# Attention scores in four quarters over two banks, V of the second half behind Q and K, and stashed MLP products two to a sub-tile

## The chip, the cores and the metric

The kernel runs on all 8 cores of one Trainium2 chip. Each core takes 16 of the 128 graphs and needs nothing from the others. The metric is the device time of the slowest core in microseconds (us). Five engines of a core matter here: TensorE (PE, with its weight loads PEld), VectorE (DVE), ScalarE (ACT), GpSimd (POOL) and SyncE (SP), which issues the transfers.

## What is computed

One layer of a graph transformer on 128 graphs of 64 nodes with 512 features, 8 heads of 64, in fp32. Cut to what matters:

```python
nx = layernorm(x, ln1_g, ln1_b)
q, k, v = nx @ Wq + bq, nx @ Wk + bk, nx @ Wv + bv          # split into 8 heads of 64
scores = einsum('bqhd,bkhd->bhqk', q, k) / sqrt(64)
attn = softmax(where(adj_mask, scores, -1e9))
x = x + einsum('bhqk,bkhd->bqhd', attn, v) @ Wo + bo
nx = layernorm(x, ln2_g, ln2_b)
out = x + gelu(nx @ W1 + b1) @ W2 + b2                       # 512 -> 2048 -> 512
```

## The kernel before

A core's 1024 rows (16 graphs of 64 nodes) are two tiles of 512 rows, and a tile is four sub-tiles of 128 rows, which is two graphs. Sub-tiles are numbered n = 0 to 7. Large products are made of three fp32r products each (`three`: high times low, high times high, low times high part), so a "unit" of 128 x 512 outputs over 512 inputs is twelve TensorE products.

Stages on TensorE:
- The first layernorm, and V, Q and K of tile 0: twelve units. The transposes of tile 1 go between the K units.
- Then the twelve units of tile 1 (`unit(1, j)`, in the sequence of `ORDER[1]`) are laid between the attention steps of sub-tiles 0 to 3. One sub-tile's attention is `scores(n)`, `transpose_probs(n)`, `attend(n)`, `project_out(n)`. Behind it `turn(8 + n)` transposes the second layernorm of that sub-tile (norms are numbered m = 0 to 7 for the first layernorm, 8 to 15 for the second).
- Attention of sub-tiles 4 to 7 is laid between the first eight products of MLP1 of tile 0 (`hidden(0)` to `hidden(7)`), whose results ScalarE puts aside (`stash`), since the table of its exponential is in use. Once the last exponential is done, `gelu_stashed` runs over them.
- Then `down` (MLP2) and `hidden` alternate to the end, for both tiles.

Around a sub-tile's attention stands a chain over three engines. VectorE: `apply_mask(n)` reads the scores from PSUM, `shift(n)` takes off the row maximum (a reduction and a subtraction), then ScalarE `exps(n)`, then VectorE `divide(n)`, TensorE `transpose_probs(n)`, ScalarE `out_pT(n)`, TensorE `attend(n)`, ScalarE `out_o(n)` (two copies, one per graph), VectorE `lo_o(n)`, TensorE `project_out(n)`, VectorE `residual(n)`. In the first half VectorE then does the second layernorm (`row_stats`, `mean_and_variance`, `centre`, with GpSimd's `norm_power` before `normalise`), all in one queue.

Each engine takes its instructions in the order in which they are written here, and waits on semaphores with constants; there is no planner. So the sequences written in the four engine functions set what waits for what. PSUM has eight banks: two for units (`ps_unit`), one each for transposes (`ps_zT`), scores (`ps_s`), transposed probabilities (`ps_pT`) and the output projection (`ps_x1`), two for attention outputs (`ps_o`). In `scores` a product of head parity e reads row half e of the array and writes partition half e, so two of the four quarters are used; `attend` uses all four.

Of the kernel before, what the change touches and what calls it, by code (L numbers as in the profile page):

```python
# [21 lines left out]
ALU = mybir.AluOpType  # L22
# [4 lines left out]
P = 128  # L27
GRAPHS, NODES, DIM, FF, HEADS = 128 // NCORES, 64, 512, 2048, 8
DH = DIM // HEADS
KC = DIM // P  # L30
# [10 lines left out]
ORDER = [list(range(UNITS)), [u for u in range(UNITS) if u != SL - 1] + [SL - 1]]  # L41
# [13 lines left out]
def build_program():  # L55
# [26 lines left out]
    with ctx:  # L82
# [68 lines left out]
        def bank(name, shape):  # L151
# [8 lines left out]
        ps_zT_other = ps_x1[:, :].rearrange("p (c t) -> p c t", c=KC)  # L160
        ps_acc = [ps_s[:, :, :, :].rearrange("p a b c -> p (a b c)"), ps_pT[:, :, :].rearrange("p a b -> p (a b)"),
                  ps_o[0][:, :], ps_o[1][:, :]]
# [89 lines left out]
        def turned(m):  # L252

            return ps_zT_other if m % 2 and not SUBS <= m < SUBS + SL else ps_zT[:, :, :]
# [78 lines left out]
        def _(pool):  # L333
# [60 lines left out]
            for t in range(SL - 1):  # L394
                add_bv(SL + t)
            norm_power(SUBS)
            norm_power(SUBS + 1)
            norm_power(SUBS + 2)
            norm_power(SUBS + 3)
# [4 lines left out]
            add_bv(SUBS - 1)  # L404
# [17 lines left out]
        def _(act):  # L422
# [102 lines left out]
            out_unit(1, 2)  # L525
            out_unit(1, 3)
            out_pT(0)
            out_o(0)
            exps(1)
            out_unit(1, Q0)  # L530
# [7 lines left out]
            out_pT(SL - 1)  # L538
            cut_hi(W1_CHUNK)
            cut_hi(W1_CHUNK + 1)  # L540
            out_o(SL - 1)
            out_unit(1, UNITS - 3)
            cut_hi(W1_CHUNK + 2)
            cut_hi(W1_CHUNK + 3)
            out_zT(SUBS + SL - 2)
            out_unit(1, UNITS - 2)
# [3 lines left out]
            exps(SL)  # L550
            stash(0)
            stash(1)
            for k in range(KC):
                cut_hi(W1_CHUNK + KC + k)
            stash(2)
            for t in range(SL):
                n = SL + t
                out_pT(n)
                if t == SL - 1:

                    gelu_stashed(0)
                    gelu_stashed(1)
                out_o(n)
                if t < SL - 1:
                    exps(n + 1)
                stash(t + 3)
                if t < SL - 1:
                    for c in range(4):
                        k = W1_CHUNK + 2 * KC + 4 * t + c
                        if k < W2_CHUNK + 2:  # L570
                            cut_hi(k)
            stash(STASH - 1)
# [15 lines left out]
        def _(dve):  # L588
# [53 lines left out]
            def apply_mask(n):  # L642

                dve.wait_ge(s_done, n + 1)
                m = mask[:, GS * n:GS * (n + 1), :].rearrange("p (a g) k -> p a g k", a=1)\
                    .to_broadcast([P, HP, GS, NODES])
                dve.tensor_tensor(probs[:, :, :, :], ps_s[:, :, :, :], m, ALU.min).then_inc(masked, 1)
# [24 lines left out]
            def residual(n):  # L672

                dve.wait_ge(o_done, n + 1)
                dve.wait_ge(bo_added, n + 1)
                dve.tensor_tensor(rows[:, n, :], ps_x1[:, :], rows[:, n, :], ALU.add).then_inc(x1_ready, 1)
# [78 lines left out]
            lo_zT(SUBS + SL - 1)  # L755
            apply_mask(SL)
            shift(SL)
            divide(SL)
# [38 lines left out]
        def _(pe):  # L797
# [96 lines left out]
            def attend(n):  # L894

                i, t = n // SL, n % SL
                pe.wait_ge(v_ready, SL * (i + 1))
                pe.wait_ge(pT_ready, n + 1)
                if n:
                    pe.wait_ge(oT_ready, n)  # L900
                for hp in range(HP):
                    for d in range(2):
                        for g in range(GS):
                            e = (g + d) % 2
                            part = slice(g * NODES, (g + 1) * NODES)
                            head = 2 * hp + e
                            ins = pe.matmul(ps_o[g][e * DH:(e + 1) * DH, hp * NODES:(hp + 1) * NODES],
                                            v[i][part, t, head * DH:(head + 1) * DH],
                                            probsT[part, hp, e * NODES:(e + 1) * NODES], start=True, stop=True)
                ins.then_inc(pv_done, 1)  # L910

            def project_out(n):
                pe.wait_ge(oT_ready, n + 1)
                if n:
                    pe.wait_ge(x1_ready, n)
                for c in range(KC):
                    if n == 0:
                        await_weight(pe, O_CHUNK + c)
                    ins = three(ps_x1[:, :], oT_hi[:, c, :], oT_lo[:, c, :], wo[0][:, c, :], wo[1][:, c, :],
# [67 lines left out]
            for u in range(1, SL):  # L987
                unit(1, u)
            transpose_probs(0)
            scores(1)  # L990
            attend(0)
            unit(1, Q0)
            project_out(0)
            for n in range(1, SL - 1):
                transpose_probs(n)
                unit(1, Q0 + 2 * n - 1)
                scores(n + 1)
                attend(n)
                unit(1, Q0 + 2 * n)
# [13 lines left out]
            for t in range(SL):  # L1013
# [46 lines left out]
```

## Time and profile before

| | |
|---|---|
| median of 3 runs | 311.32 us (311.12 to 311.38) |
| the profiled execution | 310.26 us |
| its span, slowest core (core 5) | 308.7 us (all cores 306.7 to 308.7) |
| granted TensorE clock, core 5 | 0.998 of full speed |
| busy: DVE / ACT / POOL | 47% / 30% / 35% |
| DMA, mean over the span | 60 GB/s |

The span is the time from the first to the last instruction of a core; what lies around it, 1.56 us, belongs to the execution as a whole. Shares are means over all stages. A matmul's row shows its length from start to modelled end, which overlaps the next one's, so the time that a run of products takes is read from start to start.

### The profile page before, as it was taken

To read this page: it belongs to the slowest core of one execution; us is meant where nothing else is said; L and a number is where in the kernel's file an instruction comes from. 1 tells how busy PE (TensorE), PEld (TensorE's weight loads), DVE (VectorE), ACT (ScalarE), POOL (GpSimd) and SP (SyncE) were. 2 spreads that over 40 slices of the span, in tenths; PEclk is the share of its full clock that TensorE was granted. 3 is DMA by queue.
4 is the path that set the end of the run, shared out by engine and by line. 5 is a ranking of instruction groups with operands and counts; after the bars stand their busy time and mean duration, and the time that the engine had idled before them with its cause. 6 is when DMAs were issued, how large, how long until landed. Compare 5 with 4: busy or idle time off the path is not lost.

```text
span 308.7 us, 5062 instructions; the slowest of 8 cores (306.7 to 308.7 us)
## 1 busy us (share of the span) xinstructions
PE 299.6 (97%) x1782; PEld 243.2 (79%) x1782; DVE 145.7 (47%) x244; ACT 93.0 (30%) x163; POOL 106.6 (35%) x94
## 2 busy tenths in 40 slices
PE   7999999999999999999999999999999999999993
PEld 4777888878886787777888888888888888888882
DVE  3867712467665646663697425453522212121123
ACT  2355254233335246555931131210010010101100
POOL 1618785961101736696399124500000000000000
PEclk9999999999999999999999999999999999999999
DMA  6999600000500590052550000000210000000003
GB/s 170 310 273 182 107 1 2 0 2 2 137 2 0 105 315 28 2 128 63 131 159 0 0 2 1 0 1 2 86 51 2 0 0 0 2 0 0 2 0 138
DMA packets 10014, 18.57 MB, mean 60 GB/s; under 512 B 1026, under 2 KB 1154, under 8 KB 9988
## 3 DMA queue, kind: packets, MB, share of 16 engines
q1 hardware_dynamic: 9984, 18.23, 22.4%
q8 instruction: 15, 0.25, 0.3%
q14 instruction: 11, 0.09, 0.1%
q10 hardware_dynamic: 4, 0.00, 0.0%
HBM read 16.14 MB, written 2.10 MB: 59 GB/s over the span
## 4 chain that ended last, share of the span: by engine, by line
PE 92%; DMA 2%; issue 2%; POOL 1%; SPq 1%; ACT 1%; DVE 0%; ACTq 0%; DVEq 0%; POOLq 0%
PE ps_unit L800 16%; PE ps_unit L802 15%; PE ps_unit L801 15%; PE ps_o L802 5%; PE ps_o L800 5%; PE ps_o L801 5%; PE ps_x L800 3%; PE ps_s L882 3%; PE ps_unit L854 3%; PE ps_x L802 2%; PE ps_x L801 2%; PE ps_s L802 2%; PE ps_s L801 2%; PE ps_s L800 2%; PE ps_pT L800 2%; PE ps_pT L802 2%
## 5 line engine op out<-in xcount | busy, mean ns | idle before, releaser
L689 DVE CAST h_hi<-h 128x512 fp32r<-128x512 f32 x32 | 16.4, 514 | 86.1 <-PE ps_o L802 86.0
L350 POOL TENSOR_TENSOR w_lo<-w_raw,w_hi 128x512 fp32r<-128x512 f32 x32 | 43.3, 1375 | 27.9 <-ACT w_hi L427 27.9
L800 PE MATMUL ps_unit<-yT_lo,w_hi 128*128 128x512 f32 x128 | 50.5, 394 | 0.1
L801 PE MATMUL ps_unit<-yT_hi,w_hi 128*128 128x512 f32 x128 | 49.9, 390 | 0.0
L802 PE MATMUL ps_unit<-yT_hi,w_lo 128*128 128x512 f32 x128 | 49.9, 390 | 0.0
L487 ACT ACTIVATE h<-ps_unit,cols_sb 128x512 f32<-128x512 f32 x24 | 16.5, 687 | 110.3 <-PE ps_unit L802 105.6
L344 POOL TENSOR_TENSOR rstd<-var_eps,neg_half 128x1 f32<-128x1 f32 x16 | 11.4, 716 | 51.1 <-DVE var_eps L602 51.0
L800 PEld LDWEIGHTS ps_unit<-yT_lo,w_hi 128*128 128x128 f32 x128 | 24.0, 188 | 5.3 <-issue 0.2
L802 PEld LDWEIGHTS ps_unit<-yT_hi,w_lo 128*128 128x128 f32 x128 | 24.0, 188 | 5.1
L801 PEld LDWEIGHTS ps_unit<-yT_hi,w_hi 128*128 128x128 f32 x128 | 24.0, 188 | 4.9
L691 DVE TENSOR_TENSOR h_lo<-h,h_hi 128x512 fp32r<-128x512 f32 x32 | 24.9, 777 | 3.3
L800 PE MATMUL ps_o<-w_lo,h_hi 128*128 128x512 f32 x64 | 24.9, 390 | 0.0
L802 PE MATMUL ps_o<-w_hi,h_lo 128*128 128x512 f32 x64 | 24.9, 389 | 0.0
L801 PE MATMUL ps_o<-w_hi,h_hi 128*128 128x512 f32 x64 | 24.9, 389 | 0.0
L427 ACT ACTIVATE w_hi<-w_raw 128x512 fp32r<-128x512 f32 x32 | 18.7, 621 | 0.0
L800 PEld LDWEIGHTS ps_o<-w_lo,h_hi 128*128 128x128 f32 x64 | 12.0, 188 | 2.5
L802 PEld LDWEIGHTS ps_o<-w_hi,h_lo 128*128 128x128 f32 x64 | 12.0, 188 | 2.5
L801 PEld LDWEIGHTS ps_o<-w_hi,h_hi 128*128 128x128 f32 x64 | 12.0, 188 | 2.5
L800 PE MATMUL ps_x<-wo_lo,oT_hi 128*128 128x512 f32 x32 | 13.0, 408 | 1.0 <-DVE oT_lo L667 0.9
L800 PE MATMUL ps_unit<-zT_lo,wk_hi 128*128 128x512 f32 x32 | 13.3, 415 | 0.0
L800 PE MATMUL ps_unit<-zT_lo,wq_hi 128*128 128x512 f32 x32 | 12.9, 403 | 0.3 <-POOL wq_lo L350 0.3
L595 DVE BATCH_NORM_STATS2 stats<-rows 128x6 f32<-128x512 f32 x16 | 11.0, 690 | 4.2 <-DMA rows<-x 3.8
(118 smaller groups left out, 573.1 us busy)
## 6 DMA issues: line engine op xcount, KB each, us to landing
w_raw<-W SPq DMA_DIRECT2D x16, 256.0 KB, 5.0
w_raw<-W SPq DMA_DIRECT2D x4, 1024.0 KB, 7.1
rows<-x SPq DMA_DIRECT2D x8, 256.0 KB, 8.3
out<-rows SPq DMA_DIRECT2D x8, 256.0 KB, 2.3
wv_raw<-Wv SPq DMA_DIRECT2D x4, 256.0 KB, 6.0
wq_raw<-Wq SPq DMA_DIRECT2D x4, 256.0 KB, 7.6
wk_raw<-Wk SPq DMA_DIRECT2D x4, 256.0 KB, 8.4
wo_raw<-Wo SPq DMA_DIRECT2D x1, 1024.0 KB, 15.3
```

The lines of the kernel that those rows point to most:

```text
L344: pool.tensor_tensor(rstd[:, m, :], var_eps[:, m, :], neg_half[:, :], ALU.pow).then_inc(rstd_ready, 1)
L350: pool.tensor_tensor(lo, raw, hi.bitcast(FP32), ALU.subtract).then_inc(w_ready_pool, 1)
L427: act.activation(hi, raw, ACT.Copy).then_inc(w_hi_ready, 1)
L487: act.activation(h[:, q % RING, :], ps_unit[q % 2][:, :], ACT.Gelu, bias=b1_col[:, q % FC:q % FC + 1])\
L595: dve.bn_stats(stats[:, m, :], rows[:, m % SUBS, :]).then_inc(stats_ready, 1)
L689: dve.tensor_copy(h_hi[:, q % 2, :], h[:, q % RING, :]).then_inc(h_hi_ready, 1)
L691: dve.tensor_tensor(h_lo[:, q % 2, :], h[:, q % RING, :], h_hi[:, q % 2, :].bitcast(FP32), ALU.subtract)\
L800: pe.matmul(ps, lhs_hi, rhs_lo, start=start, stop=False)
L801: pe.matmul(ps, lhs_hi, rhs_hi, start=False, stop=False)
L802: return pe.matmul(ps, lhs_lo, rhs_hi, start=False, stop=stop)
L854: ins = pe.matmul(ps_unit[t % 2][:, :], (zT_hi, zT_lo)[lhs][0][:, c, own], wv[rhs][:, c, :], start=k == 0, stop=k == len(products) - 1)
L882: ins = pe.matmul(ps_s[part, hp, g, :], qT[i][part, hp, tokens], kT[i][part, hp, tokens], start=True, stop=True)
```

## The change

Scores: the tile `ps_s` goes, and `ps_pair` takes two banks, one per graph of the sub-tile. Products of graph 0 write partition half e, those of graph 1 the other half, so that four products in a row go through four different quarters. `attend` picks its operands accordingly, and `apply_mask` reads both banks with a 4-dimensional pattern. The second bank of `ps_pair` also takes the output projection of sub-tiles 0 to 3, and `ps_zT` that of sub-tiles 4 to 7, so `scores` gets a wait on `x1_ready` and `project_out` one on `masked`.

Order of units: tile 1 computes V for its first sub-tile, then Q and K, then the other three V units; GpSimd adds V's bias accordingly.

Order of steps: `scores(n + 1)` stands ahead of a unit that used to be ahead of it, and in the second half two hidden products stand in each sub-tile (before, three stood ahead of sub-tile 4 and one or two in each).

Order of units and banks:

```diff
-ORDER = [list(range(UNITS)), [u for u in range(UNITS) if u != SL - 1] + [SL - 1]]
+ORDER = [list(range(UNITS)), [0] + list(range(SL, UNITS)) + list(range(1, SL))]
...
-        ps_s = bank("ps_s", [P, HP, GS, NODES])
...
-        ps_x1 = bank("ps_x1", [P, DIM])
...
+        ps_pair = bank("ps_pair", [P, GS, DIM])
+        ps_s = ps_pair[:, :, 0:HP * NODES].rearrange("p g (h k) -> p g h k", k=NODES)
+        ps_x1 = [ps_pair[:, 1, :], ps_zT[:, :, :].rearrange("p c t -> p (c t)")]
```

ScalarE:

```diff
-            for n in range(1, SL - 1):
+            for n in range(1, SL):
                 out_pT(n)
-                out_unit(1, Q0 + 2 * n - 1)
-                out_o(n)
-                exps(n + 1)
-                out_unit(1, Q0 + 2 * n)
-                out_zT(SUBS + n - 1)
+                if n < SL - 1:
+                    exps(n + 1)
+                    out_unit(1, 3 + 2 * n)
+                    out_o(n)
+                    out_unit(1, 4 + 2 * n)
+                    out_zT(SUBS + n - 1)
...
+            exps(SL)
             out_zT(SUBS + SL - 1)
             out_unit(1, UNITS - 1)
...
+                stash(2 * t)
                 if t == SL - 1:
                     gelu_stashed(0)
                     gelu_stashed(1)
                 out_o(n)
```

VectorE:

```diff
-            lo_zT(SUBS + SL - 1)
             apply_mask(SL)
             shift(SL)
+            lo_zT(SUBS + SL - 1)
             divide(SL)
...
```

TensorE, `scores` first, then the main sequence:

```diff
                 if n:
                     pe.wait_ge(masked, n)
-                for g in range(GS):
-                    tokens = slice((GS * t + g) * NODES, (GS * t + g + 1) * NODES)
-                    for hp in range(HP):
+                if n > 1:
+                    pe.wait_ge(x1_ready, SL if n >= SL else n - 1)
+                for hp in range(HP):
+                    for g in range(GS):
+                        tokens = slice((GS * t + g) * NODES, (GS * t + g + 1) * NODES)
                         for e in range(2):
                             part = slice(e * DH, (e + 1) * DH)
-                            ins = pe.matmul(ps_s[part, hp, g, :], qT[i][part, hp, tokens], kT[i][part, hp, tokens],
-                                            start=True, stop=True)
+                            out_part = slice((e ^ g) * NODES, ((e ^ g) + 1) * NODES)
+                            ins = pe.matmul(ps_s[out_part, g, hp, :], qT[i][part, hp, tokens],
+                                            kT[i][part, hp, tokens], start=True, stop=True)
...
-            for u in range(1, SL):
-                unit(1, u)
-            transpose_probs(0)
-            scores(1)
+            for j in range(1, SL):
+                unit(1, j, between=(lambda: (transpose_probs(0), scores(1))) if j == SL - 1 else None)
             attend(0)
-            unit(1, Q0)
+            unit(1, SL)
             project_out(0)
             for n in range(1, SL - 1):
                 transpose_probs(n)
-                unit(1, Q0 + 2 * n - 1)
                 scores(n + 1)
+                unit(1, 3 + 2 * n)
                 attend(n)
-                unit(1, Q0 + 2 * n)
+                unit(1, 4 + 2 * n)
                 project_out(n)
                 turn(SUBS + n - 1)
             transpose_probs(SL - 1)
             unit(1, UNITS - 3, between=lambda: attend(SL - 1))
             project_out(SL - 1)
             turn(SUBS + SL - 2)
+            scores(SL)
             unit(1, UNITS - 2)
             unit(1, UNITS - 1, between=lambda: turn(SUBS + SL - 1), before_chunk=KC - 1)
 
-            scores(SL)
             hidden(0)
-            hidden(1)
-            hidden(2)
-            for t in range(SL):
+            transpose_probs(SL)
+            scores(SL + 1)
+            hidden(1, between=lambda: attend(SL))
+            project_out(SL)
+            for t in range(1, SL):
                 n = SL + t
                 transpose_probs(n)
                 if t < SL - 1:
                     scores(n + 1)
-                else:
-                    hidden(t + 3)
+                hidden(2 * t)
                 attend(n)
-                hidden(t + 3 + t // (SL - 1))
+                hidden(2 * t + 1)
                 project_out(n)
```

Three places in the engines' queues, as the instructions stand there. The first is ScalarE in sub-tile 1, from `out_pT(1)` (probsT) on: oT_hi are the two copies of `out_o(1)`, probs is `exps(2)`, qT1 and kT1 are copies of units. Before:

```order
L461 ACTIVATE probsT_72<-ps_pT 128x512
L448 ACTIVATE qT1_60<-ps_unit1,cols_sb 128x512
L467 ACTIVATE oT_hi_77<-ps_o0 128x4x64
L467 ACTIVATE oT_hi_77<-ps_o1 128x4x64
L457 ACTIVATE probs_71<-probs_71 128x512
L448 ACTIVATE qT1_60<-ps_unit0,cols_sb 128x512
```

The same place on ScalarE in the changed kernel:

```order
L463 ACTIVATE probsT_72<-ps_pT 128x512
L459 ACTIVATE probs_71<-probs_71 128x512
L454 ACTIVATE kT1_62<-ps_unit1,cols_sb 128x512
L469 ACTIVATE oT_hi_77<-ps_o0 128x4x64
L469 ACTIVATE oT_hi_77<-ps_o1 128x4x64
L454 ACTIVATE kT1_62<-ps_unit0,cols_sb 128x512
```

`exps(2)` moved from behind `out_o(1)` to ahead of it and of the copy of a unit; sub-tile 2 has the same.

The second is VectorE at the end of the first half: z is `normalise(11)`, yT_lo is `lo_zT(11)`, the probs rows are `apply_mask(4)`, `shift(4)` and `divide(4)`. Before:

```order
L624 SCALAR_TENSOR_TENSOR z_66<-z_66,rstd,b_row_68 128x512
L630 TENSOR_TENSOR yT_lo_92<-ps_zT,yT_hi_91 128x4x128
L647 TENSOR_TENSOR probs_71<-ps_s,mask_73 128x512
L651 TENSOR_REDUCE rowmax<-probs_71 128x8
L653 TENSOR_TENSOR probs_71<-probs_71,rowmax 128x512
```

The same place on VectorE in the changed kernel:

```order
L632 SCALAR_TENSOR_TENSOR z_66<-z_66,rstd,b_row_68 128x512
L655 TENSOR_TENSOR probs_71<-ps_pair,mask_73 128x2x4x64
L660 TENSOR_REDUCE rowmax<-probs_71 128x8
L662 TENSOR_TENSOR probs_71<-probs_71,rowmax 128x512
L638 TENSOR_TENSOR yT_lo_92<-ps_zT,yT_hi_91 128x4x128
```

`lo_zT(11)` moved behind the three instructions of mask and shift; on ScalarE `exps(4)` stands ahead of `out_zT(11)` in the same way.

The third is ScalarE in the last sub-tile, from `out_pT(7)` on: h from h is the pair of `gelu_stashed`, h from ps_unit is `stash`. Before:

```order
L461 ACTIVATE probsT_72<-ps_pT 128x512
L481 ACTIVATE h_93<-h_93 128x512 x2
L467 ACTIVATE oT_hi_77<-ps_o0 128x4x64
L467 ACTIVATE oT_hi_77<-ps_o1 128x4x64
L476 ACTIVATE h_93<-ps_unit0,cols_sb 128x512
```

The same place on ScalarE in the changed kernel:

```order
L463 ACTIVATE probsT_72<-ps_pT 128x512
L478 ACTIVATE h_93<-ps_unit0,cols_sb 128x512
L483 ACTIVATE h_93<-h_93 128x512 x2
L469 ACTIVATE oT_hi_77<-ps_o0 128x4x64
L469 ACTIVATE oT_hi_77<-ps_o1 128x4x64
```

`stash(6)`, which stood behind `out_o(7)`, now stands ahead of the two gelus and of `out_o(7)`.

## Rows read from the trace of the kernel before

**Rows 1.** The page, part 1: busy time, share of the span, instructions.

```profile
PE 299.6 (97%) x1782; PEld 243.2 (79%) x1782; DVE 145.7 (47%) x244; ACT 93.0 (30%) x163; POOL 106.6 (35%) x94
```

**Rows 2.** Groups of instructions by form, TensorE: count, then busy us, mean ns.

```profile
L882 PE MATMUL ps_s<-kT,qT 64*64 64x64 f32 x256 | 9.2, 221 | 0.0
L907 PE MATMUL ps_o<-probsT,v 64*64 64x64 f32 x256 | 5.6, 223 | 0.0
```

**Rows 3.** Timeline of TensorE, first half: start us, length us, instruction, [idle before].

```profile
66.80 0.47 PE L800 MATMUL ps_x<-wo_lo,oT_hi 128*128 128x512 f32 x1 [0.24 <-DVE oT_lo L667]
...
77.39 0.47 PE L800 MATMUL ps_x<-wo_lo,oT_hi 128*128 128x512 f32 x1
...
88.38 0.47 PE L800 MATMUL ps_x<-wo_lo,oT_hi 128*128 128x512 f32 x1
...
96.52 0.47 PE L800 MATMUL ps_x<-wo_lo,oT_hi 128*128 128x512 f32 x1 [0.70 <-DVE oT_lo L667]
...
107.46 0.47 PE L800 MATMUL ps_unit<-yT_lo,w_hi 128*128 128x512 f32 x1
...
115.73 0.60 PE L891 MATMUL ps_pT<-ident,probs 128*128 128x128 f32 x4
```

**Rows 4.** Timeline of VectorE, sub-tile 1 and the next residual.

```profile
69.97 0.69 DVE L676 TENSOR_TENSOR rows<-ps_x,rows 128x512 f32<-128x512 f32 x1 [1.47 <-PE ps_x L802]
...
74.19 0.69 DVE L647 TENSOR_TENSOR probs<-ps_s,mask 128x512 f32<-128x512 f32 x1
...
75.78 0.69 DVE L653 TENSOR_TENSOR probs<-probs,rowmax 128x512 f32<-128x512 f32 x1
76.39 0.75 DVE L667 TENSOR_TENSOR oT_lo<-ps_o,oT_hi 128x256 fp32r<-128x256 f32 x2
...
80.91 0.69 DVE L676 TENSOR_TENSOR rows<-ps_x,rows 128x512 f32<-128x512 f32 x1 [1.82 <-PE ps_x L802]
```

**Rows 5.** Timeline of VectorE, end of the first half.

```profile
99.70 0.69 DVE L676 TENSOR_TENSOR rows<-ps_x,rows 128x512 f32<-128x512 f32 x1 [3.44 <-PE ps_x L802]
...
103.03 1.70 DVE L624 SCALAR_TENSOR_TENSOR z<-z,rstd,b_row 128x512 f32<-128x512 f32 x1
106.41 0.69 DVE L630 TENSOR_TENSOR yT_lo<-ps_zT,yT_hi 128x512 fp32r<-128x512 f32 x1 [1.68 <-ACT yT_hi L437]
...
109.09 1.05 DVE L653 TENSOR_TENSOR probs<-probs,rowmax 128x512 f32<-128x512 f32 x1
```

**Rows 6.** Timeline of ScalarE, the same stretch.

```profile
105.71 0.60 ACT L437 ACTIVATE yT_hi<-ps_zT 128x512 fp32r<-128x512 f32 x1 [2.19 <-PE ps_zT L868]
```

**Rows 7.** Timeline of TensorE, second half.

```profile
126.07 0.50 PE L800 MATMUL ps_unit<-yT_lo,w_hi 128*128 128x512 f32 x1
...
129.12 0.47 PE L800 MATMUL ps_x<-wo_lo,oT_hi 128*128 128x512 f32 x1
...
140.00 0.60 PE L891 MATMUL ps_pT<-ident,probs 128*128 128x128 f32 x4
140.35 0.48 PE L800 MATMUL ps_unit<-yT_lo,w_hi 128*128 128x512 f32 x1
...
143.30 0.69 PE L907 MATMUL ps_o<-probsT,v 64*64 64x64 f32 x32
143.92 0.50 PE L800 MATMUL ps_unit<-yT_lo,w_hi 128*128 128x512 f32 x1
...
146.78 0.39 PE L800 MATMUL ps_x<-wo_lo,oT_hi 128*128 128x512 f32 x1
```

**Rows 8.** Timeline of ScalarE, last sub-tile.

```profile
141.31 1.28 ACT L481 ACT_TABLE_LOAD   x1
142.60 1.15 ACT L481 ACTIVATE h<-h 128x512 f32<-128x512 f32 x2
144.12 0.66 ACT L467 ACTIVATE oT_hi<-ps_o 128x256 fp32r<-128x256 f32 x2 [0.36 <-PE ps_o L907]
```

**Rows 9.** Timeline of VectorE, last sub-tile.

```profile
144.60 0.76 DVE L667 TENSOR_TENSOR oT_lo<-ps_o,oT_hi 128x256 fp32r<-128x256 f32 x2 [3.58 <-ACT oT_hi L467]
```

More of the change, by code:

```diff
@@ L252, in turned @@
         def turned(m):
-            return ps_zT_other if m % 2 and not SUBS <= m < SUBS + SL else ps_zT[:, :, :]
+            if m % 2 == 0 or SUBS <= m < SUBS + SL:
+                return ps_zT[:, :, :]
+            return ps_pT[:, :, :] if m < SUBS else ps_pair[:, 1, :].rearrange("p (c t) -> p c t", c=KC)
         def transposed_rows(m):
@@ L393, in _ @@
                 add_bo(n)
-            for t in range(SL - 1):
-                add_bv(SL + t)
+            add_bv(SL)
             norm_power(SUBS)
@@ L403, in _ @@
             cut_lo(W1_CHUNK + 3)
-            add_bv(SUBS - 1)
+            add_bv(SL + 2)
+            add_bv(SL + 3)
             for k in range(W1_CHUNK + KC, W1_CHUNK + FC):
@@ L525, in _ @@
             out_unit(1, 2)
+            out_pT(0)
             out_unit(1, 3)
-            out_pT(0)
             out_o(0)
             exps(1)
-            out_unit(1, Q0)
-            for n in range(1, SL - 1):
+            out_unit(1, 4)
+            for n in range(1, SL):
                 out_pT(n)
-                out_unit(1, Q0 + 2 * n - 1)
-                out_o(n)
-                exps(n + 1)
-                out_unit(1, Q0 + 2 * n)
-                out_zT(SUBS + n - 1)
[L538 to L546, printed above, removed]
+                if n < SL - 1:
[4 more added lines that the diff above has]
+                    out_zT(SUBS + n - 1)
+                else:
+                    cut_hi(W1_CHUNK)
+                    cut_hi(W1_CHUNK + 1)
+                    out_o(n)
+                    out_unit(1, UNITS - 3)
+                    cut_hi(W1_CHUNK + 2)
+                    cut_hi(W1_CHUNK + 3)
+                    out_zT(SUBS + n - 1)
+                    out_unit(1, UNITS - 2)
+            exps(SL)
             out_zT(SUBS + SL - 1)
             out_unit(1, UNITS - 1)
-            exps(SL)
             stash(0)
+            out_pT(SL)
+            out_o(SL)
+            exps(SL + 1)
+            cut_hi(W1_CHUNK + KC)
+            cut_hi(W1_CHUNK + KC + 1)
             stash(1)
-            for k in range(KC):
-                cut_hi(W1_CHUNK + KC + k)
-            stash(2)
-            for t in range(SL):
+            cut_hi(W1_CHUNK + KC + 2)
+            cut_hi(W1_CHUNK + KC + 3)
+            for t in range(1, SL):
                 n = SL + t
                 out_pT(n)
+                if t < SL - 1:
+                    exps(n + 1)
+                stash(2 * t)
                 if t == SL - 1:
@@ L563, in _ @@
                 out_o(n)
[L564 to L572, printed above, removed]
+                if t == SL - 1:
+                    cut_hi(W2_CHUNK)
+                    cut_hi(W2_CHUNK + 1)
+                else:
+                    for c in range(KC):
+                        cut_hi(W1_CHUNK + KC * (t + 1) + c)
+                stash(2 * t + 1)
             for q in range(2, STASH):
@@ L644, in apply_mask @@
                 dve.wait_ge(s_done, n + 1)
-                m = mask[:, GS * n:GS * (n + 1), :].rearrange("p (a g) k -> p a g k", a=1)\
-                    .to_broadcast([P, HP, GS, NODES])
-                dve.tensor_tensor(probs[:, :, :, :], ps_s[:, :, :, :], m, ALU.min).then_inc(masked, 1)
+                m = mask[:, GS * n:GS * (n + 1), :].rearrange("p g (a k) -> p g a k", a=1)\
+                    .to_broadcast([P, GS, HP, NODES])
+                dve.tensor_tensor(probs[:, :, :, :].rearrange("p h g k -> p g h k"), ps_s, m, ALU.min)\
+                   .then_inc(masked, 1)
             def shift(n):
@@ L675, in residual @@
                 dve.wait_ge(bo_added, n + 1)
-                dve.tensor_tensor(rows[:, n, :], ps_x1[:, :], rows[:, n, :], ALU.add).then_inc(x1_ready, 1)
+                dve.tensor_tensor(rows[:, n, :], ps_x1[n // SL], rows[:, n, :], ALU.add).then_inc(x1_ready, 1)
             def cut_h(q):
@@ L913, in project_out @@
                 pe.wait_ge(oT_ready, n + 1)
+                if n < SL - 1:
+                    pe.wait_ge(masked, n + 2)
                 if n:
@@ L918, in project_out @@
                         await_weight(pe, O_CHUNK + c)
-                    ins = three(ps_x1[:, :], oT_hi[:, c, :], oT_lo[:, c, :], wo[0][:, c, :], wo[1][:, c, :],
+                    ins = three(ps_x1[n // SL], oT_hi[:, c, :], oT_lo[:, c, :], wo[0][:, c, :], wo[1][:, c, :],
                                 c == 0, c == KC - 1)
@@ L1005, in _ @@
             turn(SUBS + SL - 2)
+            scores(SL)
             unit(1, UNITS - 2)
             unit(1, UNITS - 1, between=lambda: turn(SUBS + SL - 1), before_chunk=KC - 1)
-            scores(SL)
             hidden(0)
-            hidden(1)
-            hidden(2)
-            for t in range(SL):
+            transpose_probs(SL)
+            scores(SL + 1)
+            hidden(1, between=lambda: attend(SL))
+            project_out(SL)
+            for t in range(1, SL):
                 n = SL + t
```

13 lines of the change are left out of this document (6 added, 7 removed).

## The prediction

> **What bounds the kernel now.** I read the page first. TensorE is busy for 299.6 of the 308.7 us span [rows 1], so the end is set by TensorE's own work and by the few places where it waits. Busy time can't show both, since a matmul's modelled tail covers short waits. So I went next to the list of groups by form for the two kinds of small products, then to the timelines of TensorE, VectorE and ScalarE in the attention stage, 50 to 150 us, the only stretch that the change reorders. Behind it the order stays as it is.
>
> In [rows 3] the reader is to see the starts of project_out for the four sub-tiles of the first half (66.80, 77.39, 88.38, 96.52) and of hidden(0) (107.46). The steps are 10.59, 10.99, 8.14 and 10.94 us. Two of these starts have idle time put down to oT_lo on VectorE (0.24 and 0.70 us). The second has none shown, but it isn't free either: in [rows 4] residual(0) starts at 69.97, the mask at 74.19, the second half of shift at 75.78 and lo_o(1) at 76.39, and project_out(1) follows 1.00 later, at 77.39. TensorE and the chain VectorE residual, normalise, mask, shift, lo_o come in together there. So work taken from TensorE in this stretch is worth nothing unless that chain gets shorter too. In the second half (sub-tiles 4 to 7) there is no normalise in the chain, and TensorE's own work rules.
>
> **The profiled execution** took 310.26 us, of which 308.7 are span and 1.56 lie around it. It is 1.06 us under the median of the runs shown, 311.32. I work out a difference on that execution and add it to the median.
>
> **Scores on four quarters.** A call of scores is busy 9.2/8 = 1.15 us, a call of attend 5.6/8 = 0.70 us, with the same 32 records in each [rows 2]. The new scores go through the quarters in attend's order, so I take attend's 0.70: 0.46 less per call. The bounds are 0 (they stay at 1.15) and 0.46.
>
> One thing differs from attend: attend gives each row half of the array its own bank, the new scores give each graph its own bank, so two row halves write one bank. In [rows 2] the old scores already do that, and records of 221 ns mean pass at 36 ns each, so they overlap.
>
> The Trainium skill (TensorEngine Tiling (Array Packing), Gotcha 1: PSUM Pressure) says that different row tiles cannot access the same PSUM bank simultaneously. By that rule the two products of one graph would go one after the other and nothing would be won; the sum by it is the second rival below. The overlap in the old scores speaks against it, but that the old calls are slower than attend could also be its trace.
>
> **Splits.** Scores and attend used to stand side by side in five sub-tiles and are now parted by a unit or hidden product in six places. Twelve products take 36 to 8.27 us, so 2.76 per twelve (115.73 - 107.46) [rows 3]. With attend behind them they take 2.95, and after it 2.86 [rows 7]. So a further block of small products costs between 0 and 0.29 us. I take 0.2.
>
> **Up to project_out(0).** Two calls of scores: -0.92. The idle 0.24 ahead of it goes, as scores(1) and with it lo_o(0) move half a unit forward; with the pipeline's gap I take -0.3. One split: +0.2. Sum -1.0 (bounds -1.2 without the split's price, -0.1 if scores gain nothing).
>
> **Sub-tiles 1 and 2: a new queue on ScalarE.** ScalarE now has exps(n+1) and a copy of a unit ahead of out_o(n), where it had out_o(n) first. exps(n+1) waits for the end of shift(n+1) on VectorE, and lo_o(n) is the next thing on VectorE behind that shift. So VectorE, which went from shift straight to lo_o, must now wait until ScalarE has done exps, the copy and out_o. Counted from residual(n-1): mask +4.22, second half of shift +5.81, its end +6.50 (0.69) [rows 4]; a hop of 0.10 between engines, as 105.71 + 0.60 to 106.41 shows [rows 5, 6]; exps 0.53 and the copy 0.57, the pace at which ScalarE starts such work (two in 1.15, of which 0.62 is the last one's length) [rows 8]; out_o to lo_o 0.48 [rows 8, 9]; lo_o to project_out 1.00 [rows 3, 4]. That is 9.18 where it was 77.39 - 69.97 = 7.42. residual(0) starts 3.17 behind project_out(0), so the step becomes 12.35.
>
> TensorE is not in time to be the later one. scores(2) waits for residual(0) (3.17 + 0.69 + 0.25 = 4.11), then 0.6, 2.95, 0.62 and 2.86 make 11.1. So about 1.2 us of waiting appears ahead of project_out(1). Its wait in scores, and the four-quarter gain of this call, are swallowed by it.
>
> First step +1.76 (12.35 - 10.59). Second step by the same chain 12.35 - 10.99 = +1.36; but residual(1) came 3.52 behind its project_out, not 3.17 [rows 3, 4], and no row says why. If that stays, +1.71. The third step keeps its order on ScalarE (no exps there), so 8.14 stays.
>
> **The end of the first half.** scores(4) now stands two units earlier. On VectorE mask(4) and shift(4) stand ahead of lo_zT(11), and on ScalarE exps(4) ahead of out_zT(11), on which hidden(0) waits. Counted from residual(3) at 99.70: normalise(11) ends at 104.73, +5.03 [rows 5]; mask +5.12; second half of shift +6.71 by the 1.59 of [rows 4]; 1.05 long, as in the row at 109.09 [rows 5], +7.76; hop 0.10 and exps 0.53, +8.39; out_zT 0.60 and hop, +9.09; lo_zT 0.69 and 0.25 to TensorE, +10.03. residual(3) is 3.18 behind project_out(3), so hidden(0) comes 13.21 behind it where it was 10.94: +2.27. TensorE would be ready at 4.12 + 0.6 + 24 products at 0.23 + 0.35 = 10.6, so it stands for some 2.5 us. Bounds: +1.9 with a shift of 0.69, +2.5 with one of 1.3.
>
> **The second half.** Three calls of scores (5 to 7): -1.38. scores(4) lies in the wait before. The 0.19 by which twelve products ahead of project_out(4) to (6) last longer than in the last sub-tile (126.07 to 129.12 against 143.92 to 146.78) [rows 7] go, three times: -0.57, as a hidden product more stands between. Three splits: +0.6. In the last sub-tile ScalarE now has stash(6), which waits for hidden(6), ahead of the table load and the two gelus, and out_o(7) behind them. Counted from transpose_probs (140.00): hidden(6) ends +3.30, stash 0.26 later lasts 0.57, table load 1.28, two gelus 1.06 [rows 8], out_o to lo_o 0.48, to project_out 1.00: +7.95 where it was 6.78 [rows 7]. So +1.17; 0 if the table is loaded while stash waits and the gelus hide, which nothing in the order suggests. Sum -0.2 (bounds -1.35 and +1.2).
>
> **Costed at nothing.** The other banks of the transposes; the 4-dimensional mask, by the 0.69 of each mask row; the bias of V, hidden as attend(4) needs one tile of it; the earlier W1 loads.
>
> **Sum.** -1.0 + 1.76 + 1.36 + 0 + 2.27 - 0.2 = +4.2, and +4.55 with the late residual. I take +4.4, in the middle: 311.32 + 4.4 = 315.7 us.
>
> **Rivals.**
> - TensorE's work decides after all and the new waits are covered. For it: it is busy 97% of the span, and steps 1 and 2 are ties. Against it: ScalarE takes its work in the written order in every timeline. Eight calls at -0.46 and six splits at +0.2 give -2.5: 308.8. It decides if the three waits on VectorE and ScalarE together add less than 2.5 us. 6%.
> - The quarters don't overlap beyond two, so scores stay at 1.15. Then +0.9 up to project_out(0) and +1.4 in the second half come on top: +6.7, 318.0. 12%.
> - Only one of the two mechanisms bites: exps comes sooner than I count in sub-tiles 1 and 2, but hidden(0) still waits: +4.4 - 3.1 = +1.3, 312.6; the other way round +2.1, 313.4. 11%.
> - The waits and the gains cancel: no step above slower by more than its bounds' best end, 311.3. 4%.
>
> That leaves 67% for the forecast, whose own range is 315.0 to 316.6. For 8 in 10 I reach to 313.2 below and 317.8 above. About 0.2%, 0.6 us, is what a measurement of this kernel can tell from no change: faster by more 7%, within it 5%, slower by more 88%.
>
> **What would show it.** In the profile after: scores at about 0.70 per call; project_out(1) and (2) with over 1 us of wait on oT_lo, steps of about 12.3; VectorE idle ahead of lo_o(1) and (2) with out_o as releaser; hidden(0) with a wait of over 2 us on the last lo_zT, some 13.2 behind project_out(3); about 1.2 us ahead of project_out(7). It is wrong if steps 1 and 2 stay at 10.6 and 11, if hidden(0) has no wait, or if scores stay at 1.15.

## The result and the profile after

The changed kernel takes 317.22 us (median; 317.07 to 317.26) against 311.35 us of the kernel before beside it. The ratio is 1.0188 with a 95% interval of 1.0168 to 1.0208: slower by 5.9 us. One of the four executions (337.06 us, four cores at a granted clock of 0.88 to 0.96) is left out of the range and the ratio, as such executions are left out of the ratios below. The forecast was 315.7 with a range of 313.2 to 317.8. The time lies in that range, but above the likeliest case's own range of 315.0 to 316.6, so one term is missing or too small.

The profiled execution took 317.26 us, with a span of 315.7 on core 4 (before: 310.26 and 308.7). The page: the span, part 1 (busy, share, instructions) and the granted clock in 40 slices.

```profile
span 315.7 us, 5071 instructions; the slowest of 8 cores (314.1 to 315.7 us)
...
PE 298.8 (95%) x1782; PEld 240.5 (76%) x1782; DVE 148.7 (47%) x244; ACT 92.0 (29%) x163; POOL 108.6 (34%) x94
...
PEclk9999999999999979999999999999999999999999
```

TensorE's busy time fell by 0.8 us against [rows 1] while the span grew by 7.0: TensorE stands longer. One slice has a lowered clock; the prediction counts nothing for that.

The groups by form show the four quarters at work (count, busy us, mean ns, idle before):

```profile
L919 PE MATMUL ps_o<-probsT,v 64*64 64x64 f32 x256 | 5.6, 224 | 0.0
L894 PE MATMUL ps_pair<-kT,qT 64*64 64x64 f32 x256 | 5.6, 224 | 1.7 <-DVE rows L685 1.7
```

Scores cost 5.6/8 = 0.70 us per call where they cost 1.15 [rows 2], exactly attend's pace.

The timeline of TensorE after (start, length, instruction, idle before): the first Q unit, project_out(0) to (3), hidden(0), project_out(7), and what lies between.

```profile
25.44 0.39 PE L809 MATMUL ps_unit<-zT_lo,wq_hi 128*128 128x512 f32 x1
...
66.31 0.39 PE L809 MATMUL ps_pair<-wo_lo,oT_hi 128*128 128x512 f32 x1
...
70.21 0.69 PE L894 MATMUL ps_pair<-kT,qT 64*64 64x64 f32 x32 [0.58 <-DVE rows L685]
...
78.49 0.47 PE L809 MATMUL ps_pair<-wo_lo,oT_hi 128*128 128x512 f32 x1 [1.05 <-DVE oT_lo L676]
...
91.09 0.47 PE L809 MATMUL ps_pair<-wo_lo,oT_hi 128*128 128x512 f32 x1 [1.00 <-DVE oT_lo L676]
...
99.24 0.47 PE L809 MATMUL ps_pair<-wo_lo,oT_hi 128*128 128x512 f32 x1 [0.70 <-DVE oT_lo L676]
...
112.74 0.47 PE L809 MATMUL ps_unit<-yT_lo,w_hi 128*128 128x512 f32 x1 [2.64 <-DVE yT_lo L638]
...
114.02 0.63 PE L810 MATMUL ps_unit<-yT_hi,w_hi 128*128 128x512 f32 x1
114.44 0.63 PE L811 MATMUL ps_unit<-yT_hi,w_lo 128*128 128x512 f32 x1
...
117.16 0.60 PE L903 MATMUL ps_pT<-ident,probs 128*128 128x128 f32 x4
...
145.76 0.60 PE L903 MATMUL ps_pT<-ident,probs 128*128 128x128 f32 x4
...
153.77 0.47 PE L809 MATMUL ps_zT<-wo_lo,oT_hi 128*128 128x512 f32 x1 [1.06 <-DVE oT_lo L676]
```

The first Q unit in before, for comparison:

```profile
24.79 0.39 PE L800 MATMUL ps_unit<-zT_lo,wq_hi 128*128 128x512 f32 x1
```

Against [rows 3, 7] the steps are 12.18 (was 10.59), 12.60 (10.99), 8.15 (8.14) and 13.50 (10.94), and from hidden(0) to project_out(7) 41.03 (39.32). With the stretch from the first Q unit of tile 0 to project_out(0), read from the starts in both traces (40.87, was 42.01), the changed stretch gives -1.14 + 1.59 + 1.61 + 0.01 + 2.56 + 1.71 = +6.3. The rest of the 7.0 lies ahead of the reordered stretch: the first Q unit starts 0.65 later on this core than on the core shown before. From core to core and run to run it starts anywhere from 23.5 to 27.3 us. Whether the change has a part in these 0.65 is not shown: the mean over eight cores is 24.4 in before, 25.2 in after and 24.6 to 25.6 in the runs below. The later part, from project_out(7) to the start of TensorE's last product, takes 156.87 (156.79).

VectorE after, sub-tile 1 and the end of the first half:

```profile
69.37 0.69 DVE L685 TENSOR_TENSOR rows<-ps_pair,rows 128x512 f32<-128x512 f32 x1 [2.65 <-PE ps_pair L811]
...
73.42 0.68 DVE L655 TENSOR_TENSOR probs<-ps_pair,mask 128x512 f32<-128x512 f32 x1
...
75.00 0.69 DVE L662 TENSOR_TENSOR probs<-probs,rowmax 128x512 f32<-128x512 f32 x1
77.37 0.76 DVE L676 TENSOR_TENSOR oT_lo<-ps_o,oT_hi 128x256 fp32r<-128x256 f32 x2 [1.68 <-ACT oT_hi L469]
...
82.04 0.69 DVE L685 TENSOR_TENSOR rows<-ps_pair,rows 128x512 f32<-128x512 f32 x1 [2.22 <-PE ps_pair L811]
...
102.42 0.69 DVE L685 TENSOR_TENSOR rows<-ps_pair,rows 128x512 f32<-128x512 f32 x1 [3.44 <-PE ps_pair L811]
...
107.36 0.68 DVE L655 TENSOR_TENSOR probs<-ps_pair,mask 128x512 f32<-128x512 f32 x1
...
108.93 1.45 DVE L662 TENSOR_TENSOR probs<-probs,rowmax 128x512 f32<-128x512 f32 x1
111.69 0.69 DVE L638 TENSOR_TENSOR yT_lo<-ps_zT,yT_hi 128x512 fp32r<-128x512 f32 x1 [1.31 <-ACT yT_hi L439]
```

GpSimd at the end of the first half:

```profile
105.60 5.90 POOL L351 TENSOR_TENSOR w_lo<-w_raw,w_hi 128x512 fp32r<-128x512 f32 x4
```

ScalarE after, the same two places and the last sub-tile:

```profile
75.79 0.63 ACT L459 ACTIVATE probs<-probs 128x512 f32<-128x512 f32 x1 [5.46 <-DVE probs L662]
76.32 0.67 ACT L454 ACTIVATE kT<-ps_unit,cols_sb 128x512 f32<-128x512 f32 x1
76.89 0.65 ACT L469 ACTIVATE oT_hi<-ps_o 128x256 fp32r<-128x256 f32 x2
...
110.47 0.63 ACT L459 ACTIVATE probs<-probs 128x512 f32<-128x512 f32 x1 [2.86 <-DVE probs L662]
111.01 0.58 ACT L439 ACTIVATE yT_hi<-ps_zT 128x512 fp32r<-128x512 f32 x1
...
149.23 0.69 ACT L478 ACTIVATE h<-ps_unit,cols_sb 128x512 f32<-128x512 f32 x1 [2.17 <-PE ps_unit L811]
149.94 1.28 ACT L483 ACT_TABLE_LOAD   x1
151.23 1.15 ACT L483 ACTIVATE h<-h 128x512 f32<-128x512 f32 x2
152.29 0.64 ACT L469 ACTIVATE oT_hi<-ps_o 128x256 fp32r<-128x256 f32 x2
```

Read the two together. VectorE's shift ends at 75.69, and instead of lo_o at once [rows 4] there are 1.68 us of idle time that ends with out_o on ScalarE. ScalarE spends that time on exps (75.79) and the copy (76.32), which now stand ahead of out_o (76.89); the 5.46 us of idle time ahead of exps show that it had nothing else to do. The same shape returns at 110.47 (exps ahead of out_zT) and at 149.23 (stash, table load and gelus ahead of out_o).

The clock in windows of after (us, then busy us of TensorE, its weight loads, VectorE, ScalarE and GpSimd, then the granted clock, DMA share, GB/s):

```profile
108.00:112.00 4.00, 2.10 (x12) 1.41 (x10) 2.48 (x4) 1.53 (x3) 4.00 (x4) 1.00 0.10 10
112.00:116.00 4.00, 3.26 (x9) 2.62 (x10) 2.32 (x4) 0.08 (x1) 1.98 (x2) 0.67 0.99 206
116.00:120.00 4.00, 4.00 (x50) 2.91 (x53) 1.38 (x2) 1.18 (x2) 0.00 (x0) 0.90 0.99 305
```

TensorE stands 2.64 us, starts hidden(0) at 112.74, and some 0.6 us later its clock falls from 2.4 to 1.2 GHz: products that start every 0.23 us start every 0.42 (114.02, 114.44). Hidden(0) takes 4.42 to the next phase (117.16 - 112.74). Core 2 is the one core on which the clock held:

```profile
core 2: 314.1 us, clock 0.999
...
core 4: 315.7 us, clock 0.993
```

On core 2 the first to twelfth start of hidden(0) lie 2.58 us apart (3.7 to 4.2 on the seven others), and hidden(0) to project_out(7) takes 39.36, not 40.8 to 41.0.

### The profile page after: what moved, and what is told of

Same layout as the page of the kernel before. It is cut to its first block, busy times and chain, and to the rows that moved or that the text cites. A ratio compares the mean times of both kernels' runs of the same rounds, so it can differ in the third digit from the quotient of the medians.

```text
span 315.7 us, 5071 instructions; the slowest of 8 cores (314.1 to 315.7 us)
## 1 busy us (share of the span) xinstructions
PE 298.8 (95%) x1782; PEld 240.5 (76%) x1782; DVE 148.7 (47%) x244; ACT 92.0 (29%) x163; POOL 108.6 (34%) x94
## 4 chain that ended last, share of the span: by engine, by line
PE 82%; DVE 5%; issue 4%; ACT 2%; DMA 2%; POOL 2%; SPq 1%; DVEq 0%; ACTq 0%; POOLq 0%
PE ps_unit L809 14%; PE ps_unit L811 13%; PE ps_unit L810 13%; PE ps_o L810 5%; PE ps_o L809 5%; PE ps_o L811 5%; PE ps_pair L809 4%; PE ps_pair L811 3%; PE ps_pair L810 3%; PE ps_unit L863 3%; PE ps_pT L809 2%; PE ps_pT L810 2%; PE ps_pT L811 2%; DMA wv_raw<-Wv 2%; PE ps_zT L809 1%
## 5 line engine op out<-in xcount | busy, mean ns | idle before, releaser
L698 DVE CAST h_hi<-h 128x512 fp32r<-128x512 f32 x32 | 18.2, 567 | 84.6 <-PE ps_o L811 84.6
L351 POOL TENSOR_TENSOR w_lo<-w_raw,w_hi 128x512 fp32r<-128x512 f32 x32 | 46.1, 1465 | 33.8 <-ACT w_hi L429 33.8
L809 PE MATMUL ps_unit<-yT_lo,w_hi 128*128 128x512 f32 x128 | 51.5, 402 | 2.6 <-DVE yT_lo L638 2.6
L811 PEld LDWEIGHTS ps_unit<-yT_hi,w_lo 128*128 128x128 f32 x128 | 24.4, 191 | 5.3
L700 DVE TENSOR_TENSOR h_lo<-h,h_hi 128x512 fp32r<-128x512 f32 x32 | 25.8, 805 | 3.3
L809 PE MATMUL ps_pair<-w_lo,h_hi 128*128 128x512 f32 x32 | 12.8, 401 | 0.0
```

Source lines behind the costliest of these rows:

```text
L351: pool.tensor_tensor(lo, raw, hi.bitcast(FP32), ALU.subtract).then_inc(w_ready_pool, 1)
L698: dve.tensor_copy(h_hi[:, q % 2, :], h[:, q % RING, :]).then_inc(h_hi_ready, 1)
L700: dve.tensor_tensor(h_lo[:, q % 2, :], h[:, q % RING, :], h_hi[:, q % 2, :].bitcast(FP32), ALU.subtract)\
L809: pe.matmul(ps, lhs_hi, rhs_lo, start=start, stop=False)
L811: return pe.matmul(ps, lhs_lo, rhs_hi, start=False, stop=stop)
```

## The experiments

The theory after the result: the loss is four places where an engine that works in written order has something else ahead of what TensorE waits for (sub-tiles 1 and 2, hidden(0), the last sub-tile), plus a lowered clock that follows the longest of these waits. The rivals: the moved scores and the parted blocks cost TensorE the time themselves, or the four quarters do. Where steps are given below, they are starts of TensorE read from all eight cores of a run; except where the clock differs between cores, these agree within 0.1 us.

**e1_exps_behind: ScalarE's order in sub-tiles 1 and 2.**

```diff
-                    exps(n + 1)
                     out_unit(1, 3 + 2 * n)
                     out_o(n)
+                    exps(n + 1)
```

> The changed kernel with one edit on ScalarE: in sub-tiles 1 and 2 exps(n+1) stands behind out_o(n) again. Theory (exps ahead of out_o makes lo_o wait): the waits ahead of project_out(1) and (2) go and TensorE's own sequence becomes the bound, 10.97 us (2.73 + 1.17 + 0.63 + 2.97 + 0.63 + 2.86) for the first step where it was 12.18, and 11.44 for the second where it was 12.60. Sum -2.4 us: 314.8 us, steps about 11.0 and 11.4. Rival 1 (the steps are long because scores waits for residual on the shared bank): the steps stay at 12.2 and 12.6, 317.2 us. Rival 2 (the chain of before alone sets the step): steps of 10.6 and 11.0, 314.0 us.

Measured: 316.0 us, ratio 1.0136 (1.0113 to 1.0159). The steps are 10.97 and 11.33 instead of 12.18 and 12.60: 2.4 us back. All else stays: 13.5 to hidden(0), the lowered clock on seven of eight cores. The waits of TensorE (in total, times, longest) tell what is late next:

```profile
PE ps_pair L894 <- DVE rows L685: 1.7, 3, 0.6
...
PE ps_pair L809 <- DVE oT_lo L676: 0.7, 1, 0.7
```

In after the second row read 2.7 in three waits; the 0.7 left is the third step's, as in [rows 3]. The first row remains: scores(n+1) now stands directly behind transpose_probs(n) and waits 0.6 for the residual of the sub-tile before. The median fell by 1.2 only. The profiled execution, 315.07, is 2.2 under that of after; its slowest core (313.5) is one whose first Q unit starts at 26.8 us, where the latest in after started at 26.1. Two more took 315.79 and 316.22, and no trace shows them. That this scatter takes the rest of the 2.4 is likely, but not shown.

**e2_zt_first: ScalarE's order ahead of hidden(0).**

```diff
-            exps(SL)
             out_zT(SUBS + SL - 1)
+            exps(SL)
             out_unit(1, UNITS - 1)
```

> The changed kernel with one edit on ScalarE: out_zT(11) stands ahead of exps(4) again (VectorE's sequence stays as changed). Theory: out_zT then runs as soon as turn(11) is done, and lo_zT(11) waits only for shift(4), so hidden(0) comes about 12.0 us behind project_out(3) where it was 13.5: -1.5. The wait ahead of it halves to about 1.1 us. If the lowered clock in hidden(0) comes from that wait, it goes as well, -1.7: together 314.0 us, hidden(0) at 2.6 us for 12 starts on all cores. Rival (the clock falls whatever the wait's length): 315.7 us, with hidden(0) still at about 4 us on most cores. Rival 2 (VectorE's mask and shift alone set hidden(0)): no change, 317.2.

Measured: 314.52 us, ratio 1.0101 (1.0084 to 1.0119). Hidden(0) starts 12.1 behind project_out(3) (13.5 in after), and its wait is

```profile
PE ps_unit L809 <- DVE yT_lo L638: 1.2, 1, 1.2
```

The window behind it (same columns as the windows of after) has the full clock:

```profile
112.00:116.00 4.00, 4.00 (x49) 3.23 (x49) 1.71 (x2) 1.18 (x2) 2.17 (x2) 1.00 0.96 217
```

On all eight cores the clock holds and hidden(0) to project_out(7) takes 39.4. So one edit on ScalarE gives 1.4 us of wait, and the 1.6 us of lowered clock go with it.

**e3_gelu_first: ScalarE's order in the last sub-tile.**

```diff
-                stash(2 * t)
                 if t == SL - 1:
                     gelu_stashed(0)
                     gelu_stashed(1)
+                stash(2 * t)
```

> The changed kernel with one edit on ScalarE: in the last sub-tile the two gelus stand ahead of stash(6) again. Theory (table load and gelus behind stash(6) delay out_o(7)): the 1.2 us ahead of project_out(7) go, 316.0 us, and the twelve products of hidden(7) take 2.86 us where they took 4.08. Rival (the wait comes from VectorE or from the products themselves): 317.2 us.

Measured: 315.87 us, ratio 1.0139 (1.0123 to 1.0155). The wait ahead of project_out(7) is gone (core 7, where the row has no idle time):

```profile
152.45 0.39 PE L809 MATMUL ps_zT<-wo_lo,oT_hi 128*128 128x512 f32 x1
```

Hidden(0) to project_out(7) takes 38.16 on the two cores whose clock held (39.36 on such a core in after): 1.20 for this place. On the six others it takes 39.6 to 39.8.

**e4_fill_wait: the stand filled.** Twelve products that nothing reads go ahead of hidden(0); its operands come as late as in after.

```diff
+            for k in range(12):
+                pe.matmul(ps_pT[:, 0:3, :].rearrange("p a b -> p (a b)"), yT_hi[:, k % KC, 0:P],
+                          yT_hi[:, k % KC, 0:3 * P], start=True, stop=True)
             hidden(0)
```

> The changed kernel with 12 further products of 128x128 by 128x384, whose result nobody reads, on TensorE between the last V unit and hidden(0), some 2.1 us of work laid into the 2.6 us wait. hidden(0) can't come earlier, as VectorE's lo_zT(11) sets it. Theory (the granted clock falls because TensorE stands still there): the clock stays at full speed, hidden(0) takes 2.6 us for its twelve starts on all cores instead of about 4, and the time falls by 1.4 to 1.7: 315.6 us. Rival (the clock falls for another reason, as the transfers and the other engines' load at this time): hidden(0) still takes about 4 us and the time stays at 317.2.

Measured: 316.28 us, ratio 1.0155 (1.0132 to 1.0178). The timeline of TensorE:

```profile
111.85 2.26 PE L1023 MATMUL ps_pT<-yT_hi 128*128 128x384 f32 x12
114.67 0.47 PE L809 MATMUL ps_unit<-yT_lo,w_hi 128*128 128x512 f32 x1 [0.57 <-DVE yT_lo L638]
...
117.51 0.60 PE L903 MATMUL ps_pT<-ident,probs 128*128 128x128 f32 x4
```

Hidden(0) waits for the same lo_zT, but takes 2.84 (4.42 in after), and the clock is 0.997 or more on every core. From project_out(3) to (7) it is 52.96, where after has 52.9 on the core whose clock held and 54.3 to 54.5 elsewhere. So it is the stand, not hidden(0) or the transfers beside it, that brings the lower clock, and the price is 1.3 to 1.6 us. The median shows 0.9 of that. The profiled execution (316.79) shows 0.5: one of its cores starts its first Q unit at 27.3 and sets the time.

**e5_quarters_only: the four quarters in the order of before.** The core of the edit:

```diff
-                for g in range(GS):
-                    tokens = slice((GS * t + g) * NODES, (GS * t + g + 1) * NODES)
-                    for hp in range(HP):
+                for hp in range(HP):
+                    for g in range(GS):
+                        tokens = slice((GS * t + g) * NODES, (GS * t + g + 1) * NODES)
...
-                            ins = pe.matmul(ps_s[part, hp, g, :], qT[i][part, hp, tokens], kT[i][part, hp, tokens],
-                                            start=True, stop=True)
+                            out_part = slice((e ^ g) * NODES, ((e ^ g) + 1) * NODES)
+                            ins = pe.matmul(ps_s[out_part, g, hp, :], qT[i][part, hp, tokens],
+                                            kT[i][part, hp, tokens], start=True, stop=True)
```

> The kernel before with one part of the change alone: scores in four quarters over two banks, with the banks and waits that go with it; the sequences of units, hidden products and copies stay as before. Theory (work taken from TensorE counts only where TensorE is the bound): two calls at 0.46 up to project_out(0), nothing in sub-tiles 1 and 2, whose steps stay at 10.6 and 10.9 to 11.0, 0.1 to 0.5 ahead of hidden(0), three calls at 0.46 in the second half: -2.4 to -2.9, 308.5 to 309.0 us. Rival (all eight calls count): -3.7, 307.7 us. Rival 2 (the new wait of scores on residual costs here too): 310.5 us or more.

Measured: 310.37 us, ratio 0.9964 (0.9937 to 0.9992): faster, but by 1.1 and not by 2.4 to 2.9. The gain sits where two calls of scores stand ahead of project_out(0) (41.05, was 42.01) and in steps 1 and 2 (10.42 and 10.81). The second half takes 39.33, as before: three calls of scores are 1.4 us shorter there and nothing is won. The group of scores has the new pace:

```profile
L887 PE MATMUL ps_pair<-kT,qT 64*64 64x64 f32 x256 | 5.6, 224 | 0.0
```

The waits of TensorE tell where it went:

```profile
PE ps_o L912 <- ACT probsT L462: 1.5, 4, 0.5
```

In this order scores(n+1) covers ScalarE's copy of the probabilities that attend(n) needs. Shorter scores uncover 0.3 to 0.5 us of it each time: 0.36 at attend(0), 0.46, 0.32 and 0.32 at attend(4) to (6).

**e6_three_mended: the three ScalarE edits together** (those of e1, e2 and e3).

> The changed kernel with the three edits on ScalarE together: exps(n+1) behind out_o(n) in sub-tiles 1 and 2, out_zT(11) ahead of exps(4), the two gelus ahead of stash(6). Theory (these three sequences are the whole loss, and add): 317.2 - 2.4 - 1.4 - 1.7 - 1.2 = 310.5 us, which is 0.9 under before; steps 11.0, 11.3, 8.1, 12.1 to hidden(0), 38.2 from there to project_out(7). Rival (the waits hide each other, so that mending one uncovers the next): 312 us or more.

Measured: 310.26 us, ratio 0.9975 (0.9952 to 0.9997). Steps 10.97, 11.31, 8.05 and 12.1, then 38.2 to project_out(7), with no lowered clock: the three places add up as they did alone. Against before that is -1.1 + 0.4 + 0.3 - 0.1 + 1.2 - 1.2 = -0.5 (the medians differ by 1.2, with an interval of 0.1 to 1.5): of the reordering the last sub-tiles gain, the first half still loses. So the rival of the moved scores holds in part: no edit on ScalarE brings back the 0.4, 0.3 and 1.2 that are left. E8 below shows the first two, and the rows of e9 the third, to come from scores standing too early.

**e7_quarters_early1: e5, and scores(1) half a unit forward as in after.**

```diff
-            for u in range(1, SL):
-                unit(1, u)
-            transpose_probs(0)
-            scores(1)
+            for j in range(1, SL):
+                unit(1, j, between=(lambda: (transpose_probs(0), scores(1))) if j == SL - 1 else None)
```

On ScalarE out_pT(0) goes ahead of the copy of that unit.

> The kernel before with the four quarters, and of the change's sequences only that transpose_probs(0) and scores(1) stand in the middle of the last unit ahead of attend(0), so that lo_o(0) is done before TensorE asks for it. Theory: the wait of 0.24 ahead of project_out(0) goes for the price of one split of 0.2, so it is 0.1 to 0.4 us under the four quarters alone: 308.4 us. Rival (the split costs more than the wait): 0.2 or more over the four quarters alone.

Measured: 309.44 us, ratio 0.9945 (0.9922 to 0.9968), 1.0 us short of the expectation for e5's reason. This version beats both kernels. The stretch to project_out(0) falls to 40.87, as in after; the rest of the trace is e5's. So of the 0.9 between the medians of e5 and e7 the traces show 0.2.

**e9_four_mended: VectorE's order too.** e6, and

```diff
-            apply_mask(SL)
-            shift(SL)
             lo_zT(SUBS + SL - 1)
+            apply_mask(SL)
+            shift(SL)
```

with exps(4) behind the copy of the last unit on ScalarE.

> The change with the three ScalarE edits, and on VectorE lo_zT(11) ahead of mask(4) and shift(4) again, exps(4) on ScalarE behind the copy of the last unit. With the three ScalarE edits alone hidden(0) started 12.1 us behind project_out(3), with 1.2 us of wait on the last lo_zT. Theory (that rest is VectorE's order): hidden(0) at 11.0 to 11.7 behind project_out(3), no more than 0.7 us of wait there; the mask and shift of sub-tile 4 then end some 3 us later, beside hidden(0) (2.7 us), so up to 0.5 us may come back as a wait ahead of transpose_probs(4). Median 309.9. Rival (TensorE's order, scores(4) ahead of the last two units, makes the 12.1): 12.1 stays, 310.3 or more.

Measured: 315.45 us, ratio 1.0098 (1.0071 to 1.0126). The expectation missed by far. Hidden(0) starts 12.0 behind project_out(3), as the rival said: turn(11), from which lo_zT follows, starts 9.57 behind project_out(3), where it was 8.46 in before. Scores(4), with 0.6 us of waiting, is what now stands ahead of it on TensorE in addition. No run moves scores(4) back alone, so this rests on the rows. (The trace names GpSimd's w_lo for the 1.1 us of wait ahead of hidden(0), but hidden(0) starts the same 0.36 behind lo_zT's end as in after.) And the wait only moved:

```profile
PE ps_pT L903 <- DVE probs L670: 2.8, 1, 2.8
```

A window behind it (columns as above), with 0.50 as the granted clock:

```profile
116.00:120.00 4.00, 4.00 (x54) 2.85 (x50) 2.07 (x3) 0.42 (x1) 0.00 (x0) 0.50 0.61 168
```

TensorE now stands 2.8 us ahead of transpose_probs(4). Only hidden(0) lies there to cover sub-tile 4's chain, where before had three hidden products (8.27 us). The expectation had counted mask, shift and exps, and left out the row sum, the reciprocal and the division behind them on VectorE. Hidden(0) to project_out(7) is 41.05 on three cores, 2.9 above e6's 38.16. On the five others the clock falls again and it is 42.6 to 43.7.

**e8_scores_behind_unit: e9, with scores(n+1) behind the unit.**

```diff
-                scores(n + 1)
                 unit(1, 3 + 2 * n)
+                scores(n + 1)
                 attend(n)
```

> As the run with four edits, and on TensorE scores(n+1) of sub-tiles 1 and 2 behind the unit again, where before had it, directly ahead of attend(n). Theory: the 0.6 us waits of scores on the residual of the sub-tile before go, and the two steps fall from 10.97 and 11.31 to the 10.42 and 10.82 that they took with the four quarters alone: -1.0 on the run with four edits, median 308.9; the second half keeps its 38.2 from hidden(0) to project_out(7) (39.3 before). Rival (attend then waits for its probabilities, as with the quarters alone, and takes the gain back): steps 10.9 and 11.3, 309.9.

Measured: 314.46 us, ratio 1.0076 (1.0053 to 1.0099). The steps fall to 10.41 and 10.84 as expected, 0.5 to 0.6 under e6, so the 0.4 and 0.3 that e6 still lost there against before come from scores standing too early. The wait of e9 stays (41.07 on the core whose clock held, 42.4 to 42.6 on the seven others, 38.2 in e6), and most of the 5.6 by which 308.9 was missed is that place and its clock; before too took 312.25 beside these two runs, where it took 311.4 to 311.5 beside the others.

## Why the prediction was right, and where it fell short

- **Scores at attend's pace:** taken 0.70, measured 0.70. The Trainium skill (TensorEngine Tiling (Array Packing), Gotcha 1: PSUM Pressure) has different row tiles kept from one bank at the same time. Here both row halves write one bank and the calls still run at the four-quarter pace, so the measurement decides, and the rival that rested on it (318.0) falls.
- **Up to project_out(0):** -1.0, measured -1.14.
- **Step 1:** +1.76 (12.35), measured +1.59 (12.18). Residual(0) came 3.06 behind project_out(0), not 3.17; from it to project_out(1) it is 9.12 (69.37 to 78.49) against the 9.18 worked out. The wait is 1.05, called 1.2. That ScalarE's order makes it is shown by e1; TensorE's own 11.1 behind it was 10.97.
- **Step 2:** +1.36, or +1.71 if residual(1) stays late. Measured +1.61: it stays late (82.04 - 78.49 = 3.55), and the chain from there is 9.05. The middle that was taken is low by some 0.1.
- **Step 3:** 0, measured 0.01.
- **Hidden(0):** +2.27 (13.21), measured +2.56 (13.50), just beyond the bound of +2.5. The second half of shift took 1.45, longer than the 1.05 chosen and the 1.3 of the bound, with mask 0.2 earlier. It ran beside GpSimd's work on W1 (105.60 to 111.50). The same instruction took 0.69 at 75.00, where GpSimd was idle, and the 1.05 came from a place in before where GpSimd was busy for a part of it (108.30 to 109.60); no run separates GpSimd from other reasons. And from lo_zT's end to TensorE it is 0.36 (112.38 to 112.74), not 0.25. E2 shows that 1.4 of it is exps ahead of out_zT.
- **Second half:** -0.2. Its parts: the wait of the last sub-tile +1.17, measured 1.20 (e3); the rest -1.35, measured -1.16 (38.16 against 39.32). Sum 0.04 where the clock held. E5 adds what the working did not say: in the order of before, with attend right behind scores, the shorter scores are worth nothing there. So the -1.38 for the quarters and the splits' price were not separate terms.
- **The step that failed: hidden(0)'s wait was priced by its own length only.** The prediction had TensorE stand for some 2.5 us and then go on at full pace. On seven of eight cores it went on at half pace, 1.4 to 1.7 us more. No term and no bound held that, although the working had the long stand in it. That is the part above the likeliest case's range: -1.14 + 1.59 + 1.61 + 0.01 + 2.56 + 0.04 is +4.7, near the +4.4 that was taken, and with 1.67 on this core it is the 6.3 of the trace. The Trainium skill (TensorE: Matmul & The Clock Gate, Part 1: The HAM clock gate) tells of a gate that halves TensorE's clock by how busy it has been; the row with 0.67 and e4's full pace agree with it.

That the time lies in the stated range is in part luck. Above 316.6 the prediction had only the rival of unchanged scores (318.0) to reach for, which did not come about, and the room made for it took in the lowered clock.

The difference of the medians, 5.9, is below the 7.0 of the two profiled executions, as the one of before (310.26) lies 1.06 under its median. Which cores keep their clock after the same stand is not settled: it was one in after, one in e1, two in e3, three in e9 and one in e8, and no run here shows what chooses them.

## What to carry to other kernels

When work is moved earlier on the engine that bounds, write down for each helper engine what now stands ahead of the piece that the bounding engine waits for next. A short instruction that itself waits is as long as its wait, and putting it behind that piece cost nothing here in e1 to e3. E9 is the other side: mask and shift put behind lo_zT(11) brought a wait of 2.8 us at the next place. So follow the chain to its end before moving a piece. Price a stand of the bounding TensorE with the clock behind it, and when a block is shortened, ask what it covered (e5).

## What the runs showed of the hardware

- A stand of TensorE of 2.6 to 2.8 us was followed by the 1.2 GHz level on most cores (seven of eight in after, e1 and e8, six in e3, five in e9); stands of 1.2 us (e2, e6) were followed by it on no core. It then ran at 0.42 us per product instead of 0.23 for some 3 us in after, and longer in e9, where a window shows 0.50.
- Products into one PSUM bank from both row halves of the array, two banks in turn, run at the same 0.70 us per 32 as products with a bank for each row half.
- The start of the first Q unit differs by up to 3.4 us between cores of one execution (23.9 to 27.3 in e4), more than any single edit gave back in the traces (3.0 in e2).
